# Attention in groups of four heads: fresh values as full-height products, one output copy a group, normalisation in place on VectorE

## The chip, the cores and the metric

The kernel runs on one core of a Trainium2 chip. The time is the device time of one execution in microseconds (us), the median over runs.

## The reference, cut to what matters

A layer of attention with a cache, then a small mixing product; both are added to x. There are 32 sequences (batches) of 32 tokens and 32 query heads that share 8 key and value heads, so one key head serves four query heads. The cache is held in pages of 32 rows, 16 pages for each sequence, which a table names. The "fresh" keys and values are those of the 32 new tokens.

```python
q = rope(rmsnorm(x @ Wq.T)); k = rope(rmsnorm(x @ Wk.T)); v = x @ Wv.T
kc = k_cache[block_table].reshape(B, 512, HK, D)      # 512 cached rows
vc = v_cache[block_table].reshape(B, 512, HK, D)
k_all = concatenate([kc, k]); v_all = concatenate([vc, v])   # 544 keys
scores = einsum(q, k_all) * SCALE                     # cached rows at or past seqlen: -1e30
probs = softmax(scores)
o = einsum(probs, v_all)
x = x + o @ Wo.T
x = x + einsum('bct,bcd->bdt', x, weights[condition])
```

## The kernel before, in words

There are three stages: `project` (queries, keys and values of the new tokens, to about 330 us), `attend` (to about 1048 us) and `finish` (output projection, residual and mixing). Only `attend` and what it loads are changed.

`attend` goes through 256 units; a unit is one batch and one key head, with its four query heads stacked as 128 rows (4 x 32 tokens) and 544 key columns. Every engine has a program of its own that runs over the units in the same order, 16 of them written out, then a loop of 16 units a trip. The order on each engine is the order of the code; semaphores couple the engines. In step u an engine works on several units at once, so that the chain of a unit is spread over five steps:

- POOL (GpSimd) rounds the keys to the matmul's format (`k_hi`, L759), VectorE (DVE) makes the remainder (`k_lo`, L821) and splits the queries (`q_hi` L819, `q_lo` L825), 128 columns for each unit.
- TensorE (PE) makes the scores as three products of 272 columns for each half (L681 to L683).
- Two steps later DVE adds the mask, writes `score` to SBUF and takes the row maximum (L836), then the bias (`nbias`, L848). Once a batch it makes the mask first (L831).
- ScalarE (ACT) takes the exponential of all 544 columns and the row sum (L730).
- In step u+3 DVE takes the reciprocal of the sum (L844). In step u+4 of POOL's program POOL multiplies `prob` by it into a second buffer, `pn` (L776); behind that stands nothing of the unit but the transposes.
- In step u+3 of its own program PE transposes the 512 cached columns of `pn` (L691) and, in every second unit, the 32 fresh columns of two units as one piece (L696). ACT copies both to SBUF (`pT` L726, `pT_fresh` L724).
- In step u+4 PE multiplies values by probabilities: four products for the cached rows over all 128 rows of the array (L709) and one for the fresh rows over 32 rows of it (L712; the trace shows two passes for each product of this type). ACT copies the 128 columns of the result, one copy a unit (L747).

The two buffers of scores, of transposed probabilities and of results, and the four of `k_hi`, `prob` and `pn` set how far an engine may run ahead. POOL also issues, in four of eight steps, the gather of 128 cached value rows for the next batch (L172, an indirect DMA), and copies the row numbers once a batch (L178), which waits for PE's products of the batch before. SyncE (SP) loads the keys and queries of the next batch when the `k_lo` of the batch before last is done, then waits for PE, loads the fresh values and stores the finished heads (L645).

Of the kernel before, what the change touches and what calls it, by code (L numbers as in the profile page):

```python
# [35 lines left out]
KEPT = 2  # L48

# [4 lines left out]
ATTN_IN = 16 * (3 + BT)  # L54
VCH = CACHED // P
# [8 lines left out]
class Unit:  # L64


    def __init__(self, base, j):
        self.base, self.j = base, j

    def back(self, n):  # L70
        return Unit(self.base, self.j - n)
# [42 lines left out]
class Late(Scope):  # L114
# [12 lines left out]
class Shared(Scope):  # L127
# [3 lines left out]
    def __init__(self, nc):  # L131
# [14 lines left out]
        self.v_fresh = sb("v_fresh", [2 * S, 2, HK // 2, D])  # L146
# [4 lines left out]
        self.attn_in, self.rows_done, self.row_set = sem("attn_in"), sem("rows_done"), sem("row_set")  # L151
        self.k_in = [sem("k_in0"), sem("k_in1")]
# [28 lines left out]
def load_fresh(nc, sh, kq_f, par, b):  # L181

    nc.sync.dma_start(sh.q_raw[:, par, :], kq_f[bass.ds(b, 1), :, HK * S:].rearrange("o d c -> d (o c)")).then_inc(sh.q_in[par], 16)
    for place in (0, PLACES - 1):
        nc.sync.dma_start(sh.k_raw[:, par, place, :], kq_f[bass.ds(b, 1), :, 0:HK * S].rearrange("o d c -> d (o c)")).then_inc(sh.k_in[par], 16)


def load_fresh_v(nc, sh, v_f, par, b):

    src = v_f[bass.ds(b, 1)].rearrange("o s (k e d) -> s e (o k) d", e=2, d=D)  # L190
    for odd in range(2):
        nc.sync.dma_start(sh.v_fresh[odd * S:(odd + 1) * S, par, :, :], src[:, odd, :, :]).then_inc(sh.vf_in[par], 16)
# [6 lines left out]
def project(nc, sh, xT, w_all, seq_tile, seq, inv_freq, sidx, q_w, k_w, pages, page_of_chunk, kT, v_c, iota, ident_d, kq_f, v_f):  # L199
# [3 lines left out]
    with s.ctx:  # L203
# [84 lines left out]
        def _(sp):  # L288
# [21 lines left out]
            def early_pages(u):  # L310
# [9 lines left out]
                for i in (n, n + 1):  # L320
                    sp.dma_start(sh.k_raw[:, b, 1 + i, :], kT[bass.ds(early_page[i], 1)].rearrange("o d c -> d (o c)")).then_inc(sh.k_in[b], 16)

            def step(u):
# [250 lines left out]
def attend(nc, sh, late, kT, v_c, kq_f, v_f, o_f, woT):  # L574
# [3 lines left out]
    with s.ctx:  # L578
# [443 lines left out]
```

## Time and profile before

| | us |
|---|---|
| median of 3 runs (lowest to highest) | 1236.64 (1236.36 to 1237.45) |
| span of the profiled execution | 1234.7 |
| PE busy, weight loads busy (span) | 1199.3, 1042.1 |
| DVE, ACT, POOL busy (span) | 998.4, 613.4, 815.5 |

The span runs from the first to the last instruction of the profiled execution; the median lies 1.9 us above it. An instruction's row in a timeline gives its start, its length, the engine, the line of the kernel, the operation and what is written from what; "PEld" are the weight loads of PE, which overlap its products. Idle time in front of an instruction stands in brackets, with what ended it. The page's slices show PE at 9 tenths busy or more through nearly all of `attend`, at the full granted clock.

### The profile page before, as it was taken

The page shows a single profiled execution, that of the slowest core. Times are in us where ns is not written, and L with a number is a line of the kernel's source. Part 1 is how long each engine was busy: PE and PEld are TensorE (multiplying, and loading weights), DVE is VectorE, ACT ScalarE, POOL GpSimd, SP SyncE. Part 2 cuts the span into 40 slices and gives each one's busy share as a digit, 9 for nine tenths or more (in the row PEclk, how much of TensorE's full clock was granted, in tenths as well). Part 3 has the DMA queues.
Part 4 walks back from the last instruction along what each step waited for, and adds up shares of the span by engine and source line. Part 5 has one row for each costly group of instructions (what it writes and reads, how often), then busy time and mean ns, then how long its engine had stood idle before and what let it go on. Part 6 is the DMA issues. An engine that isn't in the chain of part 4 may idle for free. (4 is left out here: it accounts for less than half of the span.)

```text
span 1234.7 us, 28680 instructions
## 1 busy us (share of the span) xinstructions
PE 1199.3 (97%) x7504; PEld 1042.1 (84%) x7504; DVE 998.4 (81%) x2403; ACT 613.4 (50%) x1465; POOL 815.5 (66%) x918
## 2 busy tenths in 40 slices
PE   7988999999699999999999999999999999999998
PEld 5866888888589999999999999999999998888885
DVE  6399988888799889889889889988989996554555
ACT  4344555555356666666666665666666665000000
POOL 0277988899678878888887887888878785000000
PEclk9999999999789999999999999999999999999999
DMA  6654343332657868678686886877868661646331
GB/s 228 218 161 145 119 147 119 118 111 86 196 165 264 269 219 276 226 258 273 216 270 231 258 271 219 272 228 260 269 220 274 223 227 53 182 133 175 102 102 68
DMA packets 201145, 242.38 MB, mean 196 GB/s; under 512 B 17811, under 2 KB 165779, under 8 KB 199700
## 3 DMA queue, kind: packets, MB, share of 16 engines
q1 hardware_dynamic: 181138, 174.70, 44.1%
q0 software_dynamic: 18432, 67.12, 16.5%
q10 hardware_dynamic: 1538, 0.13, 0.1%
q8 instruction: 16, 0.26, 0.1%
q14 instruction: 21, 0.17, 0.0%
HBM read 202.04 MB, written 39.85 MB: 196 GB/s over the span
## 5 line engine op out<-in xcount | busy, mean ns | idle before, releaser
L776 POOL TENSOR_SCALAR pn<-prob,rtotal 128x544 f32<-128x544 f32 x256 | 258.0, 1008 | 72.0 <-DVE rtotal L844 65.5
L730 ACT ACTIVATE prob<-score,nbias,q_scale 128x544 f32<-128x544 f32 x256 | 215.7, 843 | 130.5 <-DVE nbias L848 129.4
L709 PE MATMUL outT<-pT,v_raw 128*128 128x128 f32 x2048 | 270.6, 275 | 0.0
L709 PEld LDWEIGHTS outT<-pT,v_raw 128*128 128x128 f32 x2048 | 248.8, 192 | 0.1
L836 DVE CUSTOM_DVE_ANT_0 score<-scores,mask 128x544 f32<-128x544 f32 x256 | 184.1, 719 | 55.9 <-PE scores L683 44.9
L821 DVE TENSOR_TENSOR k_lo<-k_raw,k_hi 128x544 fp32r<-128x544 f32 x256 | 195.7, 765 | 0.2 <-issue 0.2
L681 PE MATMUL scores<-k_hi,q_hi 128*128 128x272 f32 x512 | 176.1, 344 | 9.1 <-DVE q_lo L825 8.3
L726 ACT COPY pT<-probsT 128x512 f32<-128x512 f32 x256 | 148.9, 582 | 61.7 <-PE probsT L691 61.0
L172 POOL DMA_INDIRECT v_raw<-in_v_c,row_now x128 | 149.6, 1169 | 34.6 <-issue 22.2
L759 POOL TENSOR_SCALAR k_hi<-k_raw 128x544 fp32r<-128x544 f32 x256 | 169.0, 660 | 4.1 <-POOLq L203 2.6
L467 POOL TENSOR_TENSOR o_raw<-o_raw,v_raw 128x256 f32<-128x256 f32 x160 | 142.4, 910 | 28.4 <-ACT o_raw L426 27.8
L691 PE MATMUL probsT<-ident,pn 128*128 128x128 f32 x1024 | 154.4, 273 | 0.0
L384 PE MATMUL QP<-w_hi,x_hi 128*128 128x512 f32 x368 | 151.5, 412 | 1.0 <-DVE w_lo L544 1.0
L683 PE MATMUL scores<-k_hi,q_lo 128*128 128x272 f32 x512 | 148.9, 291 | 0.0
L682 PE MATMUL scores<-k_lo,q_hi 128*128 128x272 f32 x512 | 148.8, 291 | 0.0
L825 DVE TENSOR_TENSOR q_lo<-q_raw,q_hi 128x128 fp32r<-128x128 f32 x256 | 148.1, 578 | 0.0
L386 PE MATMUL QP<-w_hi,x_lo 128*128 128x512 f32 x368 | 145.0, 394 | 0.0
L385 PE MATMUL QP<-w_lo,x_hi 128*128 128x512 f32 x368 | 144.2, 392 | 0.0
L681 PEld LDWEIGHTS scores<-k_hi,q_hi 128*128 128x128 f32 x512 | 97.0, 189 | 40.7 <-DVE k_lo L821 9.0
L712 PE MATMUL outT<-pT_fresh,v_fresh 32*128 32x128 f32 x512 | 123.7, 321 | 1.3 <-ACT pT_fresh L724 1.3
L691 PEld LDWEIGHTS probsT<-ident,pn 128*128 128x128 f32 x1024 | 122.5, 141 | 0.6 <-POOL pn L776 0.2
L423 ACT ACTIVATE o_raw<-QP 128x512 f32<-128x512 f32 x80 | 47.9, 598 | 121.8 <-PE QP L386 121.8
(104 smaller groups left out, 2096.2 us busy)
## 6 DMA issues: line engine op xcount, KB each, us to landing
k_raw<-in_kT SPq DMA_DIRECT2D x512, 128.0 KB
kq_fresh<-o_raw SPq DMA_DIRECT2D x80, 256.0 KB, 2.3
q_raw<-kq_fresh SPq DMA_DIRECT2D x32, 512.0 KB, 4.7
heads_out<-o_out SPq DMA_DIRECT2D x32, 384.0 KB, 2.5
o_raw<-heads_out SPq DMA_DIRECT2D x6, 2048.0 KB, 9.5
wo_raw<-in_w_all SPq DMA_DIRECT2D x11, 1024.0 KB, 5.6
k_raw<-kq_fresh SPq DMA_DIRECT2D x64, 128.0 KB
wo_raw<-in_woT SPq DMA_DIRECT2D x8, 1024.0 KB, 11.5
```

Source lines behind the costliest of these rows:

```text
L172: nc.gpsimd.indirect_dma_start(sh.v_raw[:, par, c, :], None, v_c, bass.IndirectOffsetOnAxis(sh.row_now[:, par, c:c + 1], 0), bounds_check= ...
L384: nc.tensor.matmul(bank[:, :], x_hi[:, k, cols], w_hi[:, slot, k, :], start=(k == 0), stop=False)
L681: nc.tensor.matmul(out, q_hi[:, p4, :], k_hi[:, p4, ks], start=True, stop=False)
L683: mm = nc.tensor.matmul(out, q_lo[:, p4, :], k_hi[:, p4, ks], start=False, stop=True)
L691: tr = nc.tensor.transpose(TPa[:, c * P:(c + 1) * P], pn[:, v.slot(NS), at + c * P:at + (c + 1) * P], ident[:, :])
L709: nc.tensor.matmul(out, v_raw[:, par, c, hd], pT[:, w.slot(2), c * P:(c + 1) * P], start=(c == 0), stop=False)
L726: nc.scalar.copy(pT[:, v.slot(2), :], TPa[:, 0:4 * P]).then_inc(pt_evac, 1)
L730: nc.scalar.activation(prob[:, u.slot(NS), :], score[:, u.slot(2), :], ACT.Exp, bias=nbias[:, u.slot(NS):u.slot(NS) + 1], scale=q_scale[:, ...
L759: nc.gpsimd.tensor_scalar(k_hi[:, p4, :].rearrange("p (n c) -> p n c", c=PSIZE), k_raw[:, par, places(h), h * PSIZE:(h + 1) * PSIZE], 1.0, ...
L776: nc.gpsimd.tensor_scalar(pn[:, v.slot(NS), :], prob[:, v.slot(NS), :], rtotal[:, v.slot(NS):v.slot(NS) + 1], 1.0, ALU.mult, ALU.mult).the ...
L821: nc.vector.tensor_tensor(k_lo[:, p4, :].rearrange("p (n c) -> p n c", c=PSIZE), k_raw[:, par, places(h), h * PSIZE:(h + 1) * PSIZE], k_hi ...
L836: nc.vector.tensor_tensor_reduce(score[:, v.slot(2), :].rearrange("p (a c) -> p a c", a=2), SP_[v.slot(2)][:, :, 0:HALF], mask[:, places(h ...
```

## The change

Units are put in groups of four heads ("quads"), two quads a batch.

- Fresh values: `v_fresh` becomes 128 rows high; the 32 rows of head i stand in rows 32i to 32i+31 of a buffer that is zero elsewhere (a memset on POOL at the start, on which SP's first load waits). The fresh probabilities of four heads are made as one 128x128 piece, transposed once a quad (TPf, a bank of its own), copied once a quad, and four full-height products a quad replace four of 32 rows.
- Output: the results of a quad fill one bank and are copied once (512 columns; for the quad with the two kept heads, two copies of 256). `o_out` has one buffer where it had two.
- Normalisation: of the cached 512 columns on DVE, in place in `prob`, behind `nbias`; of the fresh columns on POOL, once a quad. `pn` is gone.
- Query splits: one of 512 columns a quad, one quad ahead, in the steps of heads 1 and 2.
- Keys: the fresh keys stand in one place (17 places where there were 18), so one DMA a batch less; the fresh values need four DMAs where there were two. DVE's last 16 units are written out.

```diff
-        for odd in range(2):
-        nc.sync.dma_start(sh.v_fresh[odd * S:(odd + 1) * S, par, :, :], src[:, odd, :, :])...
+    for i in range(QUAD):
+        nc.sync.dma_start(sh.v_fresh[i * S:(i + 1) * S, par, :, i, :], src[:, i, :, :])...
...
 # PE
-                    if v.slot(2) == 1:
-                        tr = nc.tensor.transpose(TPa[0:2 * S, 4 * P:5 * P], both, ident[:, :])
+                    if head(v) == QUAD - 1:
+                        wait(pe, pf_done, v.quad(1))
+                        wait(pe, fresh_evac, v.quad())
+                        nc.tensor.transpose(TPf[:, 0:P], prob_fresh[:, :], ident[:, :]).then_inc(ptf_done, 1)
...
-                    nc.tensor.matmul(out, v_fresh[rows, par, h // 2, :], pT_fresh[rows, (w.j // 2) % 2, :], start=False, stop=True).then_inc(pv_done, 1)
+                    if head(w) == QUAD - 1:
+                        wait(pe, fresh_evac, w.quad(1))
+                        for i in range(QUAD):
+                            mm = nc.tensor.matmul(OP[:, g2, i * P:(i + 1) * P], v_fresh[:, par, h // QUAD, i, :], pT_fresh[:, g2, :], ...)
+                        mm.then_inc(quad_done, 1)
...
 # ACT
-                    nc.scalar.copy(dst, OP[:, w.slot(2), 0:P]).then_inc(o_evac, 1)
+                        nc.scalar.copy(dst, OP[:, g2, 0:KEPT * P].rearrange("p (h c) -> p h c", c=P))
+                        wait(act, o_sent[1 - par], trips(w, par) * 16)
+                        nc.scalar.copy(o_out[:, 0:(QUAD - KEPT) * P], OP[:, g2, KEPT * P:]).then_inc(o_evac, 1)
+                    else:
+                        nc.scalar.copy(o_out[:, (QUAD - KEPT) * P:], OP[:, g2, :]).then_inc(o_evac, 1)
...
 # POOL
-                    waits(pool, pool_passed, [(rec_done, v.n(1)), (pt_done, v.n(-2))])
-                    nc.gpsimd.tensor_scalar(pn[:, v.slot(NS), :], prob[:, v.slot(NS), :], rtotal[...], 1.0, ALU.mult, ALU.mult)
+                if v.within(UNITS) and head(v) == QUAD - 1:
+                    waits(pool, pool_passed, [(rec_done, v.n(1)), (exp_done, v.n(1)), (ptf_done, v.quad())])
+                    nc.gpsimd.tensor_tensor(prob_fresh[:, :]..., prob[:, quad2(v), :, CACHED:], rtotal[...].to_broadcast([P, QUAD, S]), ALU.mult)
...
 # DVE
-                    nc.vector.tensor_copy(q_hi[:, p4, :], q_raw[:, par, h * P:(h + 1) * P]).then_inc(qhi_done, 1)
-                    nc.vector.tensor_tensor(q_lo[:, p4, :], q_raw[:, par, h * P:(h + 1) * P], q_hi[:, p4, :].bitcast(F32), ALU.subtract)
+                    part = prob[:, quad2(w), head(w), 0:CACHED]
+                    wait(dve, rec_done, w.n(1))
+                    nc.vector.tensor_scalar(part, part, rtotal[:, quad2(w), head(w):head(w) + 1], 1.0, ALU.mult, ALU.mult).then_inc(pn_done, 1)
+                if u.within(UNITS - QUAD):
+                    if head(u) == 1:
+                        split_q_hi(u, 1)
+                    if head(u) == 2:
+                        split_q_lo(u, 1)
```

What PE has in a row in the loop before, from one unit's fresh product (L712) to the next's (x4 means four in a row; the fresh transpose L696 comes with every second unit):

```order
L712 MATMUL outT<-pT_fresh,v_fresh 128x128
L89 REGISTER_ALU
L681 MATMUL scores<-k_hi,q_hi 128x272
L682 MATMUL scores<-k_lo,q_hi 128x272
L683 MATMUL scores<-k_hi,q_lo 128x272
L681 MATMUL scores<-k_hi,q_hi 128x272
L682 MATMUL scores<-k_lo,q_hi 128x272
L683 MATMUL scores<-k_hi,q_lo 128x272
L691 MATMUL probsT<-ident,pn 128x128 x4
L696 MATMUL probsT<-ident,pn 64x128
L709 MATMUL outT<-pT,v_raw 128x128 x4
L712 MATMUL outT<-pT_fresh,v_fresh 128x128
```

After the change, the same place in a quad, from the fresh transpose (head 3's step of the transposes) to the quad's fresh products:

```order
L698 MATMUL freshT<-ident,prob_fresh 128x128
L710 MATMUL outT<-pT,v_raw 128x128 x4
L81 REGISTER_ALU
L684 MATMUL scores<-k_hi,q_hi 128x272
L685 MATMUL scores<-k_lo,q_hi 128x272
L686 MATMUL scores<-k_hi,q_lo 128x272
L684 MATMUL scores<-k_hi,q_hi 128x272
L685 MATMUL scores<-k_lo,q_hi 128x272
L686 MATMUL scores<-k_hi,q_lo 128x272
L693 MATMUL probsT<-ident,prob 128x128 x4
L710 MATMUL outT<-pT,v_raw 128x128 x4
L717 MATMUL outT<-pT_fresh,v_fresh 128x128 x4
```

The fresh product (L712) that stood between every unit's value products and the next unit's scores is gone from there; four of them (L717) stand together at the end of a quad, and three of four units have none.

On DVE, one unit in the loop before, with what each row waits for (a row "ISA" at L836 is the mask-and-maximum operation and the read of its result):

```order
L821 TENSOR_TENSOR k_lo<-k_raw,k_hi 128x544 [waits khi_done]
L825 TENSOR_TENSOR q_lo<-q_raw,q_hi 128x128 [waits qhi_done]
L836 ISA score,top_s<-scores,mask 128x544 [waits s_done,exp_done]
L836 ISA top_s 128x1
L844 RECIPROCAL rtotal<-total 128x1 [waits pn_done,exp_done]
L848 ISA [waits max_done]
L848 TENSOR_TENSOR nbias<-top_s,q_nscale 128x1
L819 CAST q_hi<-q_raw 128x128 [waits s_done]
```

And after, in the unit of head 2 of a quad, in which the second part of the query split falls:

```order
L845 TENSOR_TENSOR k_lo<-k_raw,k_hi 128x544 [waits khi_done]
L860 ISA score,top_s<-scores,mask 128x544 [waits s_done,exp_done]
L860 ISA top_s 128x1
L869 RECIPROCAL rtotal<-total 128x1 [waits exp_done]
L873 ISA [waits max_done]
L873 TENSOR_TENSOR nbias<-top_s,q_nscale 128x1
L877 TENSOR_SCALAR prob<-prob,rtotal 128x512 [waits rec_done]
L81 REGISTER_ALU
L832 TENSOR_TENSOR q_lo<-q_raw,q_hi 128x512 [waits qhi_done]
```

The two query instructions of every unit have become one each for four units, four times as wide, and every unit has the normalisation (L877) as its last instruction, behind the bias; nothing on DVE waits for POOL's normalisation (`pn_done`) any more.

## Rows read from the trace of the kernel before

**Rows 1.** Engines in the steady stretch of `attend`: us, then busy us (instructions), clock, DMA
```profile
core 0: us, PE busy (x) PEld busy (x) DVE busy (x) ACT busy (x) POOL busy (x), PEclk, DMA share, GB/s
430.00:990.00 560.00, 559.00 (x4168) 509.63 (x4167) 499.31 (x1448) 352.85 (x915) 455.27 (x533) 1.00 0.76 248
```

**Rows 2.** Waits, 430 to 990 us: total us, times, longest us
```profile
DVE score L836 <- PE scores L683: 35.1, 66, 0.8
...
PE outT L712 <- ACT pT_fresh L724: 1.0, 5, 0.2
```

**Rows 3.** Timeline of PE's weight loads, one unit: start us, length us
```profile
604.81 0.19 PEld L681 LDWEIGHTS scores<-k_hi,q_hi 128*128 128x128 f32 x1
...
605.55 0.48 PEld L691 LDWEIGHTS probsT<-ident,pn 128*128 128x128 f32 x4
606.00 0.11 PEld L696 LDWEIGHTS probsT<-ident,pn 128*64 128x64 f32 x1
606.11 0.97 PEld L709 LDWEIGHTS outT<-pT,v_raw 128*128 128x128 f32 x8
607.20 0.29 PEld L712 LDWEIGHTS outT<-pT_fresh,v_fresh 32*128 32x128 f32 x2
607.62 0.19 PEld L681 LDWEIGHTS scores<-k_hi,q_hi 128*128 128x128 f32 x1
```

**Rows 4.** Timeline of DVE, one unit
```profile
600.87 0.72 DVE L836 CUSTOM_DVE_ANT_0 score<-scores,mask 128x544 f32<-128x544 f32 x1 [0.22 <-DVE mask L831]
...
601.52 0.16 DVE L844 RECIPROCAL rtotal<-total 128x1 f32<-128x1 f32 x1
601.75 0.16 DVE L848 TENSOR_TENSOR nbias<-top_s,q_nscale 128x1 f32<-128x1 f32 x1
601.83 0.22 DVE L819 CAST q_hi<-q_raw 128x128 fp32r<-128x128 f32 x1
601.96 0.72 DVE L821 TENSOR_TENSOR k_lo<-k_raw,k_hi 128x544 fp32r<-128x544 f32 x1
602.60 0.81 DVE L825 TENSOR_TENSOR q_lo<-q_raw,q_hi 128x128 fp32r<-128x128 f32 x1
603.36 0.73 DVE L836 CUSTOM_DVE_ANT_0 score<-scores,mask 128x544 f32<-128x544 f32 x1
```

**Rows 5.** Lines L825, L831: count, length in ns, least/median/most, first and last start
```profile
L825 DVE TENSOR_TENSOR q_lo<-q_raw,q_hi x204: 274/718/1600, 428.9 to 989.2; 128x128 fp32r<-128x128 f32 x102
...
L831 DVE TENSOR_SCALAR mask<-key,seq_f x25: 472/860/869, 446.0 to 976.7; 128x512 f32<-128x512 f32 x25
```

**Rows 6.** Groups by line, 430 to 990 us: count, busy us, mean ns, idle before
```profile
L776 POOL TENSOR_SCALAR pn<-prob,rtotal 128x544 f32<-128x544 f32 x203 | 203.4, 1002 | 48.0 <-DVE rtotal L844 43.5 <-issue 0.7
...
L821 DVE TENSOR_TENSOR k_lo<-k_raw,k_hi 128x544 fp32r<-128x544 f32 x203 | 155.4, 765 | 0.0
...
L759 POOL TENSOR_SCALAR k_hi<-k_raw 128x544 fp32r<-128x544 f32 x203 | 133.8, 659 | 0.0
L825 DVE TENSOR_TENSOR q_lo<-q_raw,q_hi 128x128 fp32r<-128x128 f32 x204 | 122.3, 599 | 0.0
...
L172 POOL DMA_INDIRECT v_raw<-in_v_c,row_now x101 | 117.4, 1162 | 17.7 <-issue 17.6
...
L819 DVE CAST q_hi<-q_raw 128x128 fp32r<-128x128 f32 x203 | 51.8, 255 | 3.9 <-issue 3.9
...
L831 DVE TENSOR_SCALAR mask<-key,seq_f 128x512 f32<-128x512 f32 x25 | 21.2, 846 | 0.0
```

**Rows 7.** Timeline of DVE, a query remainder that takes long
```profile
605.12 1.58 DVE L825 TENSOR_TENSOR q_lo<-q_raw,q_hi 128x128 fp32r<-128x128 f32 x1
```

**Rows 8.** Timeline of POOL over the same stretch
```profile
605.21 0.73 POOL L776 TENSOR_SCALAR pn<-prob,rtotal 128x544 f32<-128x544 f32 x1
605.90 0.65 POOL L759 TENSOR_SCALAR k_hi<-k_raw 128x544 fp32r<-128x544 f32 x1
```

**Rows 9.** Timeline of DVE near the stage's two ends: a scaling and a cast
```profile
336.79 0.29 DVE L799 TENSOR_SCALAR q_nscale<-q_scale 128x256 f32<-128x256 f32 x1
...
1039.82 0.42 DVE L805 CAST wo_hi_even<-wo_raw 128x512 fp32r<-128x512 f32 x1
```

**Rows 10.** Timeline of ACT, one unit
```profile
604.52 0.84 ACT L730 ACTIVATE prob<-score,nbias,q_scale 128x544 f32<-128x544 f32 x1 [0.32 <-DVE nbias L848]
605.27 0.19 ACT L730 ACTIVATION_READ_ACCUMULATOR prob<-score,nbias,q_scale 128x1 f32 x1
605.36 0.24 ACT L747 COPY o_out<-outT 128x128 f32<-128x128 f32 x1
...
606.62 0.58 ACT L726 COPY pT<-probsT 128x512 f32<-128x512 f32 x1
```

More of the change, by code:

```diff
@@ L662, in _ @@
                     load_pages(par, page)
-                    wait(sp, pv_done, before)
+                    wait(sp, quad_done, quads)
                     load_fresh_v(nc, sh, v_f, par, b)
-                    store(par, trip * 2 + (par - 2), before)
+                    store(par, trip * 2 + (par - 2), quads)
             for par in range(2):
-                store(par, B - 2 + par, UNITS + (par - 1) * HK)
+                store(par, B - 2 + par, QUADS + (par - 1) * 2)
         @block.tensor
@@ L673, in step @@
                     p2, p4 = u.slot(2), u.slot(NS)
+                    if head(u) == 0:
+                        wait(pe, qlo_done, u.quad(1))
                     wait(pe, klo_done, u.n(1))
                     wait(pe, khi_done, u.n(1))
-                    wait(pe, qlo_done, u.n(1))
                     wait(pe, max_done, u.n(-1))
+                    cols = slice(head(u) * P, (head(u) + 1) * P)
+                    hi, lo = q_hi[:, quad2(u), cols], q_lo[:, quad2(u), cols]
                     for half in range(2):
@@ L721, in step @@
                     wait(act, pt_done, v.n(1))
-                    if v.slot(2) == 1:
-                        wait(act, pv_done, v.n(-3))
-                        nc.scalar.copy(pT_fresh[:, (v.j // 2) % 2, :], TPa[0:2 * S, 4 * P:5 * P]).then_inc(fresh_evac, 2)
                     wait(act, pv_done, v.n(-1))
-                    nc.scalar.copy(pT[:, v.slot(2), :], TPa[:, 0:4 * P]).then_inc(pt_evac, 1)
+                    nc.scalar.copy(pT[:, v.slot(2), :], TPa[:, :]).then_inc(pt_evac, 1)
+                    if head(v) == QUAD - 1:
+                        wait(act, ptf_done, v.quad(1))
+                        wait(act, quad_done, v.quad(-1))
+                        nc.scalar.copy(pT_fresh[:, quad2(v), :], TPf[:, 0:P]).then_inc(fresh_evac, 1)
                 if u.within(UNITS):
+                    if head(u) == 0:
+                        wait(act, pf_done, u.quad(-1))
+                    wait(act, pt_done, u.n(-7))
                     wait(act, bias_done, u.n(1))
-                    wait(act, pn_done, u.n(-3))
-                    nc.scalar.activation(prob[:, u.slot(NS), :], score[:, u.slot(2), :], ACT.Exp,
+                    nc.scalar.activation(prob[:, quad2(u), head(u), :], score[:, u.slot(2), :], ACT.Exp,
                                          bias=nbias[:, u.slot(NS):u.slot(NS) + 1], scale=q_scale[:, bass.ds(u.n(), 1)],
@@ L830, in step @@
                         wait(dve, max_done, v.n())
-                        nc.vector.tensor_scalar(mask[:, S:S + CACHED], sh.key[:, :], seq_f[:, bass.ds(batch(v), 1)], MASKED,
+                        nc.vector.tensor_scalar(mask[:, 0:CACHED], sh.key[:, :], seq_f[:, bass.ds(batch(v), 1)], MASKED,
                                                 ALU.is_ge, ALU.mult).then_inc(mask_done, 1)
@@ L841, in step @@
                     p4 = w.slot(NS)
+                    if head(w) == 0:
+                        wait(dve, pf_done, w.quad(-1))
                     wait(dve, exp_done, w.n(1))
-                    wait(dve, pn_done, w.n(-3))
-                    nc.vector.reciprocal(rtotal[:, p4:p4 + 1], total[:, p4:p4 + 1]).then_inc(rec_done, 1)
+                    nc.vector.reciprocal(rtotal[:, quad2(w), p4:p4 + 1], total[:, p4:p4 + 1]).then_inc(rec_done, 1)
                 if v.within(UNITS):
```

158 lines of the change are left out of this document (89 added, 69 removed).

## The prediction

> **What bounds the kernel now.** I read the busy table and the slices first: PE is busy nearly throughout, and the stage `attend` is the long one. Its steady stretch [rows 1] has PE busy 559.0 of 560 us at the full clock (1.00), DVE 499.3, POOL 455.3, ACT 352.9, and the DMA engines at 0.76. The groups of that stretch [rows 6] count 203 units, so a unit takes 560 / 203 = 2.76 us. The waits [rows 2] say the same from the other side: PE waits for ACT 1.0 us in all, while DVE waits 35.1 us for PE's scores, and POOL 43.5 us for DVE's reciprocal [rows 6]. So PE sets the pace and DVE is close behind: its busy time by unit is 499.3 / 203 = 2.46 us.
>
> The weight loads [rows 3] show what PE's 2.76 us are, since they come in a row without gaps except one. From start to start: scores 604.81 to 605.55, 0.74; four transposes to 606.00, 0.45; fresh transpose to 606.11, 0.11, in every second unit, so 0.055; eight passes of the cached values, 0.97 (0.121 each), which ends at 607.08; and then the fresh product, two passes over 32 rows, whose first load starts only at 607.20 and after which the next unit starts at 607.62: 0.54. The sum is 0.74 + 0.45 + 0.055 + 0.97 + 0.54 = 2.755, as the count of units says.
>
> **The change on PE.** A fresh product at full height is a product like those of L709: same 128 rows, 128 columns, two passes. At 0.121 a pass it takes 0.24 where it took 0.54: 0.30 less. The fresh transpose is one a quad at about 0.11, 0.03 a unit in place of 0.055. The new unit is 0.74 + 0.45 + 0.97 + 0.24 + 0.03 = 2.43 us, 0.325 less. This is TensorE's bound. From both sides: the gain at the fresh product is at least 0 (if 0.54 were something else than the 32 rows) and at most 0.54 - 0.24, since nothing runs a pass of that shape faster than 0.121 in this trace.
>
> The 32-row product costs more than a full one by 0.30 us, with 0.12 us of no load ahead of it [rows 3]. The Trainium skill has two rules on this. TensorEngine Tiling (Array Packing), section Key Properties, says that changing the tiling mode drains the engine; the gap agrees with it. TensorE: Matmul & The Clock Gate, section Why this matters for your kernels, says that a single product of 32 rows takes as long as one of 128; by that alone the height would save nothing, and the unit would stay near 2.73. This is rival E below.
>
> **The change on DVE.** First what a unit takes there with nothing in its way, start to start [rows 4]: mask-and-maximum to reciprocal 0.65; to the bias 0.23; to the query cast 0.08; to `k_lo` 0.13; to `q_lo` 0.64; and `q_lo`, at its least length of 0.274 [rows 5] and with the 0.08 by which successive instructions overlap, 0.20. Sum 1.93. The mask once in 8 units, at its least 0.472 [rows 5] and with the 0.22 that the next instruction waits [rows 4], adds 0.09: 2.02.
> - Removed: the query pair of each unit, 0.13 + 0.20 = 0.33.
> - Added, the query pair a quad. The 512-column cast took 0.42 [rows 9], 0.34 without the overlap. The 512-column remainder has no row in the stage without a wait; `k_lo` is the same operation on 544 columns and takes 0.64, so 0.60. Together 0.94 / 4 = 0.235 a unit.
> - Added, the normalisation, 128x512 by a column scalar, once a unit. The trace of before has no such row. It lies between the cast of the same size, 0.42 [rows 9], and the mask operation, 0.472 at its least; a scaling of half the size takes 0.29 [rows 9], which fits 0.42. Upper bound: if it ran as slowly as `k_lo`, 0.68. I take 0.47, less 0.08: 0.39.
> Sum 2.02 - 0.33 + 0.235 + 0.39 = 2.32 a unit, without waits.
>
> Now the waits that are inside the instructions. A `q_lo` that needs 0.274 lasted 1.58 [rows 7], and exactly until POOL's `pn` and the `k_hi` behind it had ended [rows 8]; it then gave way. The same pair of engines costs DVE today, from means less least lengths [rows 5, 6]: `q_lo` 0.599 - 0.274 = 0.325, `k_lo` 0.765 - 0.72 = 0.045, the cast 0.255 - 0.22 = 0.035, the mask (0.846 - 0.472) / 8 = 0.047. That is 0.45 a unit, and 2.02 + 0.45 = 2.47 is the 2.46 found above. `pn` starts when DVE's reciprocal is done, so it always falls on the instructions that follow; with `pn` goes the main source. What is left on POOL is `k_hi` (0.66 a unit), the gather (1.16 [rows 6], in half of the units; it issues a transfer, and I take it to lengthen nothing on DVE) and the fresh normalisation, one 128x128 operation a quad, no longer than `k_hi` (under 0.66, 0.16 a unit). In the steady state `k_hi` waits for the same event as DVE's mask-and-maximum, the end of a unit's scores; the two are 0.66 and 0.72 long and the latter is not one of those that were lengthened. So in five of eight units I expect no loss. In two of eight the fresh normalisation, which waits for the reciprocal, pushes `k_hi` onto DVE's normalisation or `k_lo`, and in one of eight the copy of the row numbers, which waits for PE, does. Each can cost up to 0.66: at most 0.25 a unit, at least 0. I take 0.16, and DVE needs 2.48 us a unit.
>
> The Trainium skill (SBUF — State Buffer, section Who interferes with whom) says that DVE in a two-port mode or with two SBUF inputs and a GpSimd operation exclude each other for a whole instruction. The trace's `q_lo` agrees. By the rule the normalisation, which can run in such a mode, becomes one more candidate in every unit; rival D below is what it would do at its worst.
>
> **The other engines.** ACT: the exponential and its read, 0.75 + 0.09 start to start, and `pT` 0.58 [rows 10] stay; the four copies of 0.24 become one or two, at most about 0.7 a quad. It stays below 353 / 203 = 1.74 a unit: no bound, and the copies and the shorter POOL program are worth nothing by themselves. POOL falls from 455.3 / 203 = 2.24 to 0.66 + 0.58 + 0.16 = 1.4. DMA: 0.76 of 22.1 us a batch is 16.8 us of work; one fresh-key load less (128 KB of 248 GB/s x 22.1 us = 5.5 MB), against a batch of 8 x 2.48 = 19.8: a share of 0.83. The loads start from the same events as now, so I cost it at nothing; if it is late, POOL's `k_hi` of a batch's first unit waits. SP's two more fresh-value DMAs stand in front of the store of `o_out`, on whose landing ACT's copy of the next quad now waits; that copy is a quad later (some 9.9 us), and the two DMAs and the store take under 5: nothing.
> New waits on PE: for `pf_done` ahead of the fresh transpose. Queued behind it are the value products and the next scores. The fresh normalisation is ready two steps earlier than PE comes there (the reciprocal of a unit is done in DVE's step u+3, which in the steady state is more than a unit ahead of PE's), so nothing.
> **Ends of the stage.** Before the first scores DVE now splits 512 query columns: 0.2 + 0.4 more. At the end PE has four fresh products after the last unit (0.97 for 0.54) and ACT copies 512 columns, near 0.58 for 0.24: 0.8 more. With a slip at the last quad I take 1.8 us in all.
>
> **The sum.** DVE at 2.48 is just above PE at 2.43, so the unit goes to 2.48: 2.755 - 2.48 = 0.275 by 256 units, 70.4 us, less 1.8: 68.6. The profiled span of 1234.7 becomes 1166.1; the median lies 1.9 above the span, so 1168 us.
>
> **The rivals.**
> - B, PE stays the bound: `k_hi` and the mask-and-maximum do run side by side, and DVE needs under 2.43. For it: DVE's own sum is only 2.32. Against it: three of eight units break the pattern. 0.325 x 256 = 83.2 less 1.8: 1155 us. No case goes lower.
> - C, DVE is clearly the bound: once DVE is late, its port-using instructions no longer meet `k_hi` at a fixed place. They fill about 60% of a unit and would lose half of 0.66 on the average, 0.2, more where one waits behind another; with 0.3, DVE needs 2.62, and the gain is 0.135 x 256 - 1.8 = 32.8: 1204 us. For it: today's 0.45; against it: POOL's load on the port halves.
> - D, slower: `k_hi` catches DVE's normalisation or `k_lo` in every unit for its full 0.66. DVE needs 2.98, 0.225 x 256 = 57.6 and 1.8 more than now: 1296 us. It decides slower from a loss of 2.755 - 2.32 = 0.435 a unit on, which is today's loss. Against it: DVE would then be late, and a late DVE starts `k_lo` before `k_hi` of four units on is released.
> - E, the height saves nothing, because the 0.54 is a wait for semaphores and not the 32 rows: only the transposes' 0.03 by 256 less 1.8 remains, 1231 us. Against it: the gaps stand before and after the product alike, in nearly every unit, with 1.0 us of waiting for ACT in the whole stretch.
>
> **Chances.** The forecast 0.48 (its own range 1158 to 1185), B 0.25, C 0.18, D 0.05, E 0.04. The range of 8 in 10 takes B and most of C: 1152 to 1204. 0.2% is 2.5 us, about what a measurement of this kernel can tell from no change. Faster by more: the forecast, B, C and E, 0.94 with a little left for mishaps at their edges; within 0.2% 0.01; slower 0.05.
>
> **What would show it.** Right: fresh products at full height with loads 0.12 apart and no gap before them; PE's unit at 2.43 to 2.5; the normalisation near 0.45; `q_lo` of 512 columns near 0.7; DVE over 93% busy; POOL near 60%. Wrong: `k_hi` or DVE's normalisation lengthened in every unit (C, D); gaps on PE of which most end with DVE's `prob` or `k_lo` would say DVE is the bound, none would say B; a fresh product of 0.5 us would say E; idle POOL ahead of `k_hi` at the batches' starts would say that the loads are late.

## The result, and the profile after

The changed kernel takes 1217.03 us (median of 4 runs, 1215.53 to 1217.74), the kernel before 1236.5 beside it: a ratio of 0.9843, 95% interval 0.9831 to 0.9855. The direction is the forecast one, the size is not: 19.5 us less where 68.6 were forecast, and the time lies outside the range. The span fell from 1234.7 to 1213.6 us.

The engines over the steady stretch of `attend`, as in [rows 1]:

```profile
core 0: us, PE busy (x) PEld busy (x) DVE busy (x) ACT busy (x) POOL busy (x), PEclk, DMA share, GB/s
430.00:990.00 560.00, 509.20 (x4225) 487.15 (x4224) 540.89 (x1384) 328.21 (x757) 345.13 (x392) 1.00 0.75 250
```

The bound has moved. PE was busy in 559.0 of 560 us, now in 509.2; DVE went from 499.3 to 540.9, 97%. The clock (1.00) and the DMA share (0.75) are as before. The groups below count 209 units, so a unit takes 560 / 209 = 2.68 us where it took 2.76. The waits of the same stretch, against [rows 2] (total us, times, longest us):

```profile
ACT prob L739 <- DVE nbias L873: 232.8, 209, 1.9
POOL prob_fresh L785 <- DVE rtotal L869: 118.5, 52, 3.7
POOL row_now L171 <- PE outT L717: 73.7, 27, 2.7
PE probsT L693 <- ACT pT L729: 50.7, 103, 0.8
PEld probsT L693 <- DVE prob L877: 26.4, 26, 1.0
...
DVE score L860 <- PE scores L686: 0.2, 1, 0.2
```

DVE's 35.1 us of waiting for scores are gone (0.2), and PE, which waited for hardly anything, now waits for ACT's copy of `pT` (50.7 us in its own row; the row of its weight loads has 26.4 us for the normalised `prob`). In ACT's program that copy stands behind the exponential, which waits for DVE's bias (232.8 us), so this wait too leads back to DVE. The groups (count, busy us, mean ns, idle before):

```profile
L845 DVE TENSOR_TENSOR k_lo<-k_raw,k_hi 128x544 fp32r<-128x544 f32 x209 | 193.2, 924 | 0.9
L768 POOL TENSOR_SCALAR k_hi<-k_raw 128x544 fp32r<-128x544 f32 x209 | 182.7, 884 | 3.5
...
L877 DVE TENSOR_SCALAR prob<-prob,rtotal 128x512 f32<-128x512 f32 x209 | 117.3, 561 | 0.0
L832 DVE TENSOR_TENSOR q_lo<-q_raw,q_hi 128x512 fp32r<-128x512 f32 x52 | 46.2, 889 | 0.0
L873 DVE TENSOR_TENSOR nbias<-top_s,q_nscale 128x1 f32<-128x1 f32 x209 | 42.2, 202 | 12.6
...
L855 DVE TENSOR_SCALAR mask<-key,seq_f 128x512 f32<-128x512 f32 x26 | 12.5, 482 | 0.0
```

This is where the time went. `k_lo` has a mean of 0.924 us where [rows 6] have 0.765, `k_hi` 0.884 where they have 0.659. Neither instruction was changed. Their own lines show that this is not even over the units (length in ns, least/median/most):

```profile
L845 DVE TENSOR_TENSOR k_lo<-k_raw,k_hi x209: 709/722/1164, 429.6 to 988.3; 128x544 fp32r<-128x544 f32 x105
...
L877 DVE TENSOR_SCALAR prob<-prob,rtotal x209: 471/480/1168, 431.4 to 989.9; 128x512 f32<-128x512 f32 x105
```

The timelines of the two engines over one such stretch show why. First POOL:

```profile
605.57 0.67 POOL L785 TENSOR_TENSOR prob_fresh<-prob,rtotal 128x128 f32<-128x128 f32 x1 [0.93 <-DVE rtotal L869]
606.21 2.15 POOL L768 TENSOR_SCALAR k_hi<-k_raw 128x544 fp32r<-128x544 f32 x2
608.52 1.12 POOL L165 DMA_INDIRECT v_raw<-in_v_c,row_now  x1 [0.17 <-issue]
609.68 1.71 POOL L768 TENSOR_SCALAR k_hi<-k_raw 128x544 fp32r<-128x544 f32 x2
```

and DVE over the same time:

```profile
605.49 0.48 DVE L877 TENSOR_SCALAR prob<-prob,rtotal 128x512 f32<-128x512 f32 x1
605.89 0.89 DVE L832 TENSOR_TENSOR q_lo<-q_raw,q_hi 128x512 fp32r<-128x512 f32 x1
606.70 1.16 DVE L845 TENSOR_TENSOR k_lo<-k_raw,k_hi 128x544 fp32r<-128x544 f32 x1
607.78 0.71 DVE L860 CUSTOM_DVE_ANT_0 score<-scores,mask 128x544 f32<-128x544 f32 x1
...
609.11 1.16 DVE L845 TENSOR_TENSOR k_lo<-k_raw,k_hi 128x544 fp32r<-128x544 f32 x1
```

After its wait for `rtotal` POOL runs two `k_hi` back to back (606.21 to 608.36), then a gather, then two more (609.68 to 611.39). Two at their least length would take 1.3 us; these take 2.15 and 1.71. Each pair overlaps a `k_lo` of 1.16 us, 0.44 longer than its 0.72. `q_lo` (605.89) starts behind the fresh normalisation (605.57), overlaps the start of `k_hi` and takes 0.89; in experiment 8, where one that starts ahead of POOL's instruction takes 0.69, its mean is 0.70.

Means less undisturbed lengths, by unit: `k_lo` 0.924 - 0.72 = 0.204; the normalisation 0.561 - 0.475 = 0.086; `q_lo` (0.889 - 0.70) / 4 = 0.047; the bias 0.202 - 0.16 = 0.042; the mask 0. The sum is 0.38 us, and 2.32 + 0.38 = 2.70 against the measured 2.68. Nearly half of the `k_lo` are long (1.0 to 1.16 us), and one in eight of the normalisations is near 1.1.

PE did what it was meant to do. Its weight loads at the end of a quad, against [rows 3]:

```profile
600.13 0.97 PEld L710 LDWEIGHTS outT<-pT,v_raw 128*128 128x128 f32 x8
601.03 0.97 PEld L717 LDWEIGHTS outT<-pT_fresh,v_fresh 128*128 128x128 f32 x8
601.92 0.19 PEld L684 LDWEIGHTS scores<-k_hi,q_hi 128*128 128x128 f32 x1
```

The gap of 0.12 us ahead of the fresh product is gone, and the eight fresh passes take 0.89 us from start to start: 0.111 each, 0.22 a unit. The same interval for the cached values (600.13 to 601.03) shows that eight of their passes, too, take 0.90 and not 0.97: the last load's length overlaps the next load's start.

### The profile page after: what moved, and what is told of

It reads as the page before. It is cut to its first block and busy times, and to the rows that moved or that the text cites. A ratio compares the mean times of both kernels' runs of the same rounds, so it can differ in the third digit from the quotient of the medians.

```text
span 1213.6 us, 27530 instructions
## 1 busy us (share of the span) xinstructions
PE 1118.9 (92%) x7440; PEld 997.3 (82%) x7440; DVE 1031.6 (85%) x2274; ACT 572.6 (47%) x1241; POOL 661.3 (54%) x727
## 5 line engine op out<-in xcount | busy, mean ns | idle before, releaser
L845 DVE TENSOR_TENSOR k_lo<-k_raw,k_hi 128x544 fp32r<-128x544 f32 x256 | 236.6, 924 | 1.0
L768 POOL TENSOR_SCALAR k_hi<-k_raw 128x544 fp32r<-128x544 f32 x256 | 223.0, 881 | 15.5 <-PE scores L686 9.4
L693 PE MATMUL probsT<-ident,prob 128*128 128x128 f32 x1024 | 158.7, 278 | 59.7 <-ACT pT L729 59.3
L693 PEld LDWEIGHTS probsT<-ident,prob 128*128 128x128 f32 x1024 | 112.1, 141 | 86.0 <-issue 52.0
L684 PE MATMUL scores<-k_hi,q_hi 128*128 128x272 f32 x512 | 170.2, 332 | 9.5 <-DVE q_lo L832 4.7
L165 POOL DMA_INDIRECT v_raw<-in_v_c,row_now x128 | 154.2, 1205 | 37.7 <-issue 25.7
L729 ACT COPY pT<-probsT 128x512 f32<-128x512 f32 x256 | 145.9, 570 | 2.1 <-PE probsT L693 2.1
L877 DVE TENSOR_SCALAR prob<-prob,rtotal 128x512 f32<-128x512 f32 x256 | 143.2, 559 | 0.0
L785 POOL TENSOR_TENSOR prob_fresh<-prob,rtotal 128x128 f32<-128x128 f32 x64 | 39.9, 624 | 155.2 <-DVE rtotal L869 155.2
L685 PEld LDWEIGHTS scores<-k_lo,q_hi 128*128 128x128 f32 x512 | 98.7, 193 | 0.0
```

The costliest lines, as they stand in the source:

```text
L165: nc.gpsimd.indirect_dma_start(sh.v_raw[:, par, c, :], None, v_c, bass.IndirectOffsetOnAxis(sh.row_now[:, par, c:c + 1], 0), bounds_check= ...
L684: nc.tensor.matmul(out, hi, k_hi[:, p4, ks], start=True, stop=False)
L685: nc.tensor.matmul(out, hi, k_lo[:, p4, ks], start=False, stop=False)
L693: tr = nc.tensor.transpose(TPa[:, c * P:(c + 1) * P], prob[:, quad2(v), head(v), c * P:(c + 1) * P], ident[:, :])
L729: nc.scalar.copy(pT[:, v.slot(2), :], TPa[:, :]).then_inc(pt_evac, 1)
L768: nc.gpsimd.tensor_scalar(k_hi[:, p4, :].rearrange("p (n c) -> p n c", c=PSIZE), k_raw[:, par, :, h * PSIZE:(h + 1) * PSIZE], 1.0, 1.0, AL ...
```

## Experiments

In the tables of engines below the stretch is 450 to 950 us, and a unit's time is 500 us over the number of units, counted by the weight loads (second column of counts): 20.25 a unit after the change (6 + 4 + 8 + 2 and one in four), 20.5 before. In experiments 8 and 9 PE leaves `attend` before 950 us (its last loads of the stage start at 941.10 and 937.70), so the stretch there is 450 to 900. By this count the kernel before has 3719 / 20.5 = 181.4 units (2.756 us), the changed one 3774 / 20.25 = 186.4 (2.683). The columns are those of the table of engines in the section on the result.

**Theory.** DVE is the bound, its own work is the 2.32 us of the prediction, and the 0.36 on top are lost where POOL's `k_hi` and DVE's instructions meet. **Rivals**: the moved normalisation is the cost, whoever works beside it; the full height brought nothing; PE was at its floor of 2.43 anyway.

### 1. The key rounding on ScalarE

```diff
 # POOL
-                    nc.gpsimd.tensor_scalar(k_hi[...], k_raw[...], 1.0, 1.0, ALU.mult, ALU.mult).then_inc(khi_done, 1)
 # ACT, behind the exponential of unit u, for unit u + 4
+                nc.scalar.copy(k_hi[...], k_raw[...]).then_inc(khi_done, 1)
```

> The changed kernel with k_hi moved from GpSimd to ScalarE (a copy of 544 columns, four units ahead, behind the exponential). Theory 1: VectorE is the bound and 0.38 us of its 2.69 us a unit are lost to GpSimd at the shared SBUF port, nearly all against k_hi. Without k_hi on GpSimd VectorE needs 2.32 to 2.36, TensorE's 2.43 becomes the bound: a unit of 2.43 to 2.50, 1155 to 1172 us. Rival 2, the loss is no matter of the port but of where VectorE waits for others: then k_lo stays near 0.92 us on the average and the time near 1217. Rival 3, ScalarE's chain (exponential, key copy, transposed copy) takes over: k_lo is short, but TensorE waits for ScalarE's pT, over 1180 us.

Measured: 1149.63 us (1149.47 to 1149.99), ratio 0.9299 (0.9283 to 0.9314).

The engines:

```profile
450.00:950.00 500.00, 490.65 (x4179) 481.75 (x4179) 472.62 (x1365) 432.47 (x954) 167.33 (x178) 1.00 0.81 271
```

Its groups (count, busy us, mean ns, idle before):

```profile
L853 DVE TENSOR_TENSOR k_lo<-k_raw,k_hi 128x544 fp32r<-128x544 f32 x206 | 153.4, 745 | 0.8
...
L732 ACT CAST k_hi<-k_raw 128x544 fp32r<-128x544 f32 x205 | 129.4, 631 | 0.0
...
L885 DVE TENSOR_SCALAR prob<-prob,rtotal 128x512 f32<-128x512 f32 x207 | 99.6, 481 | 0.0
...
L840 DVE TENSOR_TENSOR q_lo<-q_raw,q_hi 128x512 fp32r<-128x512 f32 x51 | 45.3, 889 | 0.0
```

DVE has the same program as in the changed kernel. With `k_hi` gone from POOL, its `k_lo` falls from 0.924 to 0.745, its normalisation from 0.561 to 0.481, and the unit from 2.683 to 500 / 206.4 = 2.42: 67 us over the kernel. `q_lo` keeps its 0.889, since the fresh normalisation, on which it fell, is still POOL's. The losses left are 0.025 + 0.006 + 0.047 = 0.08, and 2.32 + 0.08 = 2.40 against 2.42. This shows the theory's two halves: the own work was sized right, and nearly all of the loss is the meeting with `k_hi`. It also answers the rival of the moved normalisation: here it stays on DVE, and the time falls all the same. The time is below the range expected, since PE's floor is lower than was thought then (experiment 9).

### 2. The key rounding on ScalarE in the kernel before

The same edit in the old kernel.

> The kernel before with k_hi moved from GpSimd to ScalarE, nothing else. Theory 1: before, TensorE was the bound at 2.755 us a unit, and VectorE's losses at the port cost nothing: VectorE's lines get shorter (k_lo, the query remainder, the mask), the time stays within 0.3% of the kernel before. Rival: the losses counted already before, and it gains 10 us or more; or ScalarE at about 2.35 us of work a unit becomes late and it is slower by over 5 us.

Measured: 1232.87 us (1231.82 to 1234.87), ratio 0.9978 (0.9969 to 0.9988).

The engines:

```profile
450.00:950.00 500.00, 500.00 (x3730) 456.17 (x3730) 427.76 (x1295) 414.91 (x1001) 319.84 (x296) 1.00 0.76 250
```

Two groups of DVE:

```profile
L829 DVE TENSOR_TENSOR k_lo<-k_raw,k_hi 128x544 fp32r<-128x544 f32 x182 | 130.8, 718 | 0.0
L833 DVE TENSOR_TENSOR q_lo<-q_raw,q_hi 128x128 fp32r<-128x128 f32 x182 | 109.8, 603 | 0.0
```

PE is busy in 500.0 of 500 us and stays the bound; the edit that is worth 67 us after the change is worth 3 before it. It relieves DVE of less here, too: `k_lo` falls from 0.765 [rows 6] to its undisturbed 0.718, but `q_lo` stays at 0.603, because what it meets is `pn` [rows 7, 8], which POOL still makes (the expectation had it shorter). DVE's busy time by unit falls from 2.46 to 427.76 / 182 = 2.35 us, 0.11, and nearly none of it reaches the time. Losses have to be priced for the state after a change, if they set the unit there.

### 3. The normalisation back on POOL

```diff
 # DVE, behind nbias, of cached columns
-                    nc.vector.tensor_scalar(part, part, rtotal[...], 1.0, ALU.mult, ALU.mult).then_inc(pn_done, 1)
 # POOL, u.back(4), in place, all else of the change kept
+                    nc.gpsimd.tensor_scalar(part, part, rtotal[...], 1.0, ALU.mult, ALU.mult).then_inc(pn_done, 1)
```

> The changed kernel with only the normalisation of the cached columns back on GpSimd, in place. Theory 1: VectorE falls to about 1.92 us a unit without waits and is no bound; GpSimd needs 0.66 + 1.0 + 0.6 + 0.16 = 2.4 us; TensorE's 2.43 and GpSimd are close, a unit of 2.45 to 2.55, 1160 to 1185 us, so faster than the changed kernel. Rival 2: the time is not set by VectorE; near 1217 or slower.

Measured: 1233.97 us (1232.75 to 1235.10), ratio 0.9986 (0.9976 to 0.9995), far above what was expected.

The engines:

```profile
450.00:950.00 500.00, 442.84 (x3681) 424.77 (x3680) 414.72 (x1023) 290.28 (x660) 452.80 (x522) 1.00 0.74 243
```

and its waits (total us, times, longest us):

```profile
DVE k_lo L849 <- POOL k_hi L768: 68.1, 76, 1.4
PEld probsT L693 <- POOL prob L786: 47.6, 54, 1.3
PE probsT L693 <- POOL prob L786: 35.3, 34, 1.1
```

POOL is now the late one (452.8 of 500 us): DVE waits 68.1 us for its `k_hi`, PE 35.3 for its normalisation (47.6 in the row of its weight loads, which shows the same waits). The unit is 500 / 181.7 = 2.75. The time is that of rival 2 of this run, and in this kernel DVE does not set it; that says nothing against DVE as the bound of the changed kernel, because the edit makes POOL the bound. It does show that the normalisation on DVE, which costs 0.4 us a unit, is worth 17 us against leaving it on POOL together with `k_hi`.

### 4. The height alone, in the kernel before

```diff
-                    nc.tensor.matmul(out, v_fresh[rows, par, h // 2, :], pT_fresh[rows, ...], start=False, stop=True)
+                    nc.tensor.matmul(out, v_raw[:, par, 0, hd], pT[:, w.slot(2), 0:P], start=False, stop=True)
```

> The kernel before, with one thing changed: the fresh product of each unit (32 rows of the array) is replaced by a product over all 128 rows, of the first 128 cached rows again (so the fresh values are left out of the result). Theory 1: the 32 rows cost 0.30 us a unit; TensorE then needs 2.455 and VectorE 2.47 with its losses; a unit of 2.47 to 2.55 and 1165 to 1185 us: the height alone brings more than the whole change. Rival, the 0.54 us of the fresh product is a wait: no gain, 1230 us or more.

Measured: 1211.79 us (1211.13 to 1212.12), ratio 0.9799 (0.9782 to 0.9815).

The engines:

```profile
450.00:950.00 500.00, 473.20 (x3858) 454.34 (x3858) 481.12 (x1338) 309.99 (x847) 420.42 (x494) 1.00 0.77 257
```

the groups of the query split:

```profile
L819 DVE CAST q_hi<-q_raw 128x128 fp32r<-128x128 f32 x188 | 93.5, 497 | 2.1 <-issue 1.1
L825 DVE TENSOR_TENSOR q_lo<-q_raw,q_hi 128x128 fp32r<-128x128 f32 x188 | 91.9, 489 | 0.0
```

and PE's weight loads around one such product (start us, length us):

```profile
600.53 0.30 PEld L712 LDWEIGHTS outT<-pT,v_raw 128*128 128x128 f32 x2
600.75 0.19 PEld L681 LDWEIGHTS scores<-k_hi,q_hi 128*128 128x128 f32 x1
```

One line is worth 24 us, more than the whole change. The kernel leaves the fresh values out. The product at full height takes 0.22 us from start to start (600.53 to 600.75) where 32 rows took, by the corrected interval of the values, 607.62 - (606.11 + 0.89) = 0.62 [rows 3]. So rival E falls: the 0.4 us are the 32 rows. What the Trainium skill says in TensorEngine Tiling (Array Packing), section Key Properties, that a change of the tiling mode drains the engine, agrees with this pair.

The expected 1165 to 1185 was missed for the same reason as the prediction. As soon as PE lets go, DVE is the bound (481.1 of 500), and its losses grow and change place: the query cast, 0.255 in [rows 6], has a mean of 0.497 here, the query remainder falls from 0.599 to 0.489. The unit is 500 / 188.2 = 2.66, 0.64 above DVE's own 2.02.

### 5. POOL's order loosened

```diff
-GATHER_LAG = 6
-GATHER_AT = (1, 3, 5, 6)
+GATHER_LAG = 8
+GATHER_AT = (1, 2, 3, 4)
 # POOL, fresh normalisation
-                v = u.back(4)
+                v = u.back(5)
```

With this POOL waits less for PE ahead of the row numbers and less for DVE ahead of the fresh normalisation, so it is not late with the `k_hi` behind them.

> The changed kernel with GpSimd's own order loosened, nothing else: the fresh normalisation one step later (behind the next k_hi), the copy of the row numbers two steps later, where what it waits for is done, and the gathers in the four steps behind it. Theory 1a, the loss at the port comes from a backlog: GpSimd stands for up to 3.7 us before the fresh normalisation and 2.7 us before the row copy, and then runs the k_hi it owes one behind the other, against VectorE's k_lo and query remainder. Then k_lo's mean falls from 0.92 us to 0.80 or less and the time to 1165 to 1195 us. Rival 1b: k_hi meets VectorE's instructions wherever it is released; k_lo stays above 0.87 and the time above 1205 us.

Measured: 1197.95 us (1197.35 to 1200.08), ratio 0.9695 (0.9677 to 0.9713), between the two theories.

The groups:

```profile
L845 DVE TENSOR_TENSOR k_lo<-k_raw,k_hi 128x544 fp32r<-128x544 f32 x191 | 159.3, 834 | 0.0
L768 POOL TENSOR_SCALAR k_hi<-k_raw 128x544 fp32r<-128x544 f32 x192 | 151.5, 789 | 168.1 <-PE scores L686 112.7 <-DVE k_lo L845 44.6 <-DMA k_raw<-in_kT 8.1
...
L855 DVE TENSOR_SCALAR mask<-key,seq_f 128x512 f32<-128x512 f32 x24 | 20.5, 854 | 0.0
```

`k_hi`, which had no idle time to speak of ahead of it (3.5 us), now has 168.1, most of it ended by the scores. That is the event at which the prediction had placed it, and `k_lo`'s loss falls from 0.20 to 0.11. But the unit only falls to 500 / 190.9 = 2.62. The normalisation is down to 0.482, but the mask now takes 0.854 for 0.48 and the bias 0.268 for 0.16, and `q_lo` keeps its 0.889. By unit the losses are 0.114 + 0.007 + 0.047 + 0.108 + 0.047 = 0.32 (`k_lo`, normalisation, `q_lo`, bias, mask) where the changed kernel had 0.38, and 2.32 + 0.32 = 2.64 against 2.62. So POOL's backlog behind its two waits makes roughly half of the `k_lo` loss, and part of what is saved comes back at other instructions.

### 6. Without the normalisation

The cached columns are not normalised by anyone; the rest is the changed kernel.

> The changed kernel without the normalisation of the cached columns (the result is not normalised there). Theory 1: VectorE loses 0.40 us of work and some of its losses, and needs about 2.2 us; TensorE is the bound at 2.43: 1155 to 1170 us. If k_hi still lengthens k_lo by 0.2 us a unit and the time falls all the same, the loss matters only because VectorE is the bound. Rival: near 1217, then something other than VectorE's load sets the pace.

Measured in a single run: 1139.95 us.

The engines:

```profile
450.00:950.00 500.00, 496.05 (x4274) 492.93 (x4273) 423.96 (x1175) 355.55 (x763) 312.44 (x385) 1.00 0.80 272
```

and `k_lo` in the stretch 430 to 930 us:

```profile
L845 DVE TENSOR_TENSOR k_lo<-k_raw,k_hi 128x544 fp32r<-128x544 f32 x212 | 164.8, 777 | 4.2 <-POOL k_hi L768 2.1 <-issue 1.3
```

The unit is 500 / 211.0 = 2.37 with PE busy in 496.1. That is below the prediction's PE floor of 2.43, so that floor was wrong. The corrected sum, with the intervals seen above, is 0.74 + 0.45 + 0.89 + 0.22 + 0.03 = 2.33. The expectation had asked whether `k_hi` would still lengthen `k_lo` by 0.2 us: it does not, by 0.06 only. With the same `k_hi` on POOL, the loss is small where DVE waits for PE's scores (44.4 of 500 us) and is not the bound.

### 7. Key rounding on ScalarE and the normalisation on POOL

The edits of experiments 1 and 3 together.

> The changed kernel with k_hi on ScalarE and the normalisation of the cached columns on GpSimd, in place. If VectorE at 2.33 us a unit and TensorE are both near the bound of the version with k_hi on ScalarE alone (a unit of 2.42), VectorE now has 1.93 and some losses, GpSimd 1.8, ScalarE 2.1, and TensorE alone is the bound, at 0.74 + 0.45 + 0.89 + 0.22 + 0.03 = 2.33: 1128 to 1142 us. Rival: the chain through GpSimd (reciprocal, normalisation, transposes) or the loads of values set a pace of their own: 1145 us or more.

Measured: 1152.95 us (1150.18 to 1155.30), ratio 0.9333 (0.9315 to 0.9350): no better than experiment 1 alone.

The engines:

```profile
450.00:950.00 500.00, 487.59 (x4181) 482.72 (x4180) 424.80 (x1158) 440.52 (x954) 377.82 (x386) 1.00 0.81 271
```

and its waits:

```profile
PEld outT L710 <- DMA v_raw<-in_v_c,row_now: 16.7, 19, 1.6
PE outT L710 <- DMA v_raw<-in_v_c,row_now: 12.0, 14, 1.3
...
PE probsT L693 <- POOL prob L794: 0.2, 1, 0.2
```

DVE has slack (424.8) and PE does not wait for POOL's normalisation (0.2 us). It waits for the cached values: 12.0 us in 14 waits by its own row. The row of its weight loads (16.7 us) shows the same waits a second time. The gathers are issued by POOL behind its normalisations, and the last of a batch is issued in the same step, by the count of the programs, in which PE comes to the batch.

### 8. The same with the gathers closer together

```diff
-GATHER_AT = (1, 3, 5, 6)
+GATHER_AT = (1, 2, 3, 4)
```

> The version with the key rounding on ScalarE and the normalisation on POOL took 1152.95 us at 2.427 us a unit, with PE waiting 12.0 + 16.7 us for the value loads in 500 us (33 times) and PE busy 486.7. Here the four gathers of a batch are issued in POOL's steps 1, 2, 3, 4 behind the copy of the row numbers in place of 1, 3, 5, 6, so the last one two steps earlier. Theory 1 (the value loads set that version's time): the waits for v_raw go to nearly nothing and the unit falls to 2.33 to 2.38, towards PE's own sum of 2.33; 28.7 us of 500 are 0.14 us a unit, so up to 36 us over the stage's 256 units, less what takes their place: 1125 to 1142 us. Theory 2 (POOL's chain sets it: row numbers, gathers and normalisation back to back, with the transposes waiting behind): gathers closer together delay three normalisations in a row, the waits of PE move to the transposes, and the time stays at 1148 to 1160 us.

Measured: 1130.30 us (1129.84 to 1131.59), ratio 0.9141 (0.9126 to 0.9157). This is the fastest complete version, 106 us below the kernel before and 87 below the changed one.

The engines:

```profile
450.00:900.00 450.00, 448.73 (x3889) 448.32 (x3888) 386.20 (x1081) 405.36 (x889) 351.77 (x361) 1.00 0.85 286
```

The longest of DVE's waits, and below it the group of the query remainder (both 450 to 950 us):

```profile
DVE score L872 <- PE scores L686: 41.7, 77, 1.4
```

```profile
L844 DVE TENSOR_TENSOR q_lo<-q_raw,q_hi 128x512 fp32r<-128x512 f32 x51 | 35.8, 702 | 0.0
```

No wait of PE for the values is left, and PE is busy in 448.7 of 450 us; the unit is 450 / 192.0 = 2.34, 0.08 less than in experiment 7. Theory 1 of this run holds, but its price of 0.14 us a unit had added two rows that show the same waits; taken once, they are 0.06 (PE's row) to 0.08 (the loads'). DVE waits for PE's scores again, so PE is the bound. `q_lo` takes 0.702: the one at 600.32 starts 0.05 us ahead of a normalisation on POOL and takes 0.69, and the normalisation beside it lasts 1.76.

### 9. PE's floor

Key rounding on ScalarE, the normalisation left out.

> Key rounding on ScalarE, and the normalisation of the cached columns left out (so the output isn't normalised there). DVE keeps about 2.33 - 0.39 = 1.94 us a unit, POOL nearly nothing. Theory: PE's own sum, with eight value passes at 0.111 and the fresh ones at 0.22, is 0.74 + 0.45 + 0.89 + 0.22 + 0.03 = 2.33, so the unit is 2.33 to 2.36 and the time 1149.6 - (2.427 - 2.345) x 256 = 1128.6, 1123 to 1134 us. If the sum of the prediction, 2.43, were PE's floor after all, and something else had hidden in the 1140 of the version without normalisation, the time stays at 1148 or above. If ScalarE (key rounding, exponential, copies: 432.6 of 500 us busy in the kernel with the key rounding alone) sets the pace, the unit is about 2.40 and the time 1143.

Measured: 1128.23 us (1127.70 to 1129.51), ratio 0.9128 (0.9113 to 0.9144).

The engines:

```profile
450.00:900.00 450.00, 450.00 (x3904) 450.00 (x3903) 378.62 (x1086) 408.11 (x891) 154.02 (x169) 1.00 0.87 288
```

PE is busy in all of the 450 us, at 450 / 192.7 = 2.335 a unit. That is its floor, and the corrected sum of 2.33. Leaving the normalisation out altogether is only 2 us faster than experiment 8.

## Why the prediction was wrong, by its own steps

- **PE bounds the kernel before, DVE is close behind**: right. Experiment 2 shows the first from the other side, experiment 4 the second.
- **The fresh product at full height**: right in mechanism; 0.62 became 0.22, a gain of 0.40 where 0.30 was forecast. The step read the row's length of 0.97 as the time of eight passes, which is 0.89 from start to start, and so charged 0.08 to the wrong side. The passes take 0.111, not 0.121.
- **PE's floor of 2.43, and "no case goes lower" than 1155 us**: wrong by the same reading. The floor is 2.335 (experiment 9; 2.34 in experiment 8), and five versions ran below 1155.
- **DVE's own work**: right. The normalisation takes 0.471 to 0.480 where it is not lengthened (0.47 taken), the 512-column remainder 0.70 (0.68 taken, with its overlap). Experiment 1 measures a unit of 2.42 with 0.08 of loss left in it.
- **The waits inside DVE's instructions, taken as 0.16 and at most 0.25**: this is the step that failed. It is 0.38. The unit came to 2.68 where 2.48 was forecast, and 0.20 x 256 = 51 us are the 49.1 that are missing.
- Why it failed: the step let `k_hi` fall on the mask-and-maximum in five of eight units, because both wait for the end of the scores, and counted three exceptions. [rows 6] gave it no support: in the kernel before, with `pn` still in POOL's program, `k_hi` has no idle time at all ahead of it. The trace of after has `k_hi` waiting for scores hardly at all: POOL comes out of its waits for `rtotal` (118.5 us) and for PE (73.7 us) late, with two `k_hi` due, and runs them against whatever DVE has. Experiment 5, which takes most of these waits away, brings `k_hi` back to the scores and halves the loss of `k_lo`. The bound "at most 0.25" was a count of occasions for a POOL that is on time.
- The loss of today, 0.45, was itself too small, as the bias was left out:

```profile
L848 DVE TENSOR_TENSOR nbias<-top_s,q_nscale 128x1 f32<-128x1 f32 x203 | 42.8, 211 | 12.6
```

With its 0.211 - 0.16 = 0.05 the loss is 0.50; that 2.02 + 0.45 met the 2.46 of busy time confirms nothing, since busy time leaves out the gaps that the 2.02 hold. On the prediction's own lines, without the bias, the loss after the change is 0.34.

- **Rival C** named this, "once DVE is late, its port-using instructions no longer meet `k_hi` at a fixed place", but priced it at 0.3 by an average over places. It is the mechanism that came, with a chance of 0.18, and its 1204 us is 13 us short: the measured state has a fixed, worse pattern, at 0.38. Today's loss of 0.45 was the nearest row, and it was used against C only by the argument that POOL's load halves.
- **Rival B** did not come; with PE's floor at 2.335 and DVE's own 2.32 it needed a loss of nearly nothing. **Rival D**: `k_hi` does not catch DVE in every unit; its break-even loss of 0.435 was not far from 0.38. **Rival E**: fell in experiment 4.
- The Trainium skill's SBUF — State Buffer, section Who interferes with whom, says that a DVE instruction with two inputs in SBUF contends with a GpSimd instruction that reads SBUF. The trace agrees: `k_lo`, with two, is 0.44 longer beside a `k_hi`, and each of two `k_hi` up to 0.42. The prediction used the rule for a worst case and not for the likeliest.
- **The ends of the stage, 1.8 us**: not seen. The span fell by 21.1, the units give (2.756 - 2.683) x 256 = 19.
- **ACT, POOL, DMA no bound; SP's order worth nothing; the new wait on `pf_done` free**: right for this kernel (328.2 and 345.1 of 560 us, DMA share 0.75, no wait of PE for the fresh normalisation among its waits). POOL takes 345.1 / 209 = 1.65 a unit where 1.4 was forecast, since `k_hi` is lengthened too.

Still open: why the height alone (experiment 4, 1211.79) is faster than the change with the normalisation on POOL (experiment 3, 1233.97). Both have POOL normalising. POOL is busy 452.80 / 181.7 = 2.49 us a unit in the one and 420.42 / 188.2 = 2.23 in the other, so POOL is the bound in experiment 3 and DVE in experiment 4; but the two kernels differ in buffers, query splits and copies, and which of these makes POOL's work longer was not taken apart. Nor was it tried how fast experiment 1 becomes with the gathers closer together.

## What to carry to other kernels

When a change lets go of the bound, price the next engine in the state in which it is the bound. Its lengthened instructions are no longer covered and may meet the other engine in a new rhythm, so start from the nearest row: here today's 0.45 us lay closer to the measured 0.38 than the 0.16 of a count of occasions. An operation whose engine lengthens the bound engine's instructions can be worth moving to one that does not: the rounding cost ScalarE 0.63 us a unit and gave 67 us back. Do not add the waits of PE and of its weight loads; they show the same idle time twice. And check that a steady stretch does not run past the stage's end in a faster version. Take the time of a row of loads from its start to the next row's start, not from its length.

## What the runs showed of the hardware that was not expected

- VectorE and GpSimd lose on both sides where they meet: `k_lo` goes from 0.72 to 1.16 us, and a pair of `k_hi` from 1.3 to 1.71 or 2.15. The fresh normalisation, 128x128, takes 0.67 beside `q_lo`, as long as a 128x544 rounding by itself, and 0.39 in experiment 7. Of two that overlap, the one that started first kept its length: `q_lo` takes 0.69 when it starts 0.05 us ahead of POOL's instruction (experiment 8) and 0.89 when it starts behind one.
- A product over 32 rows between products over 128 costs 0.62 us where the full one costs 0.22 (experiment 4).
- ScalarE rounds 128x544 in 0.631 us where GpSimd needs at least 0.63 and, beside DVE, 0.884.
